# Attention's second half on eight cores: queries, scaling and output of three quarters by turns, and the output bias added by TensorE

## The edit

The second half of attention becomes four stages: in stage t, TensorE, ScalarE and VectorE do for each of 8 steps a group of queries of quarter t+2, one broadcast and scaling of quarter t+1, and half a chunk of output of quarter t. Quarters 0 and 1 have their queries ahead of it. Qf has three buffers instead of two, and x1r four instead of six. The bias is no longer added by GpSimd: GpSimd splits it once into three bf16 parts (`bo3`), and a ninth matmul of each output group adds them. Mw is made through two pairs of banks instead of one. Two units of the shared expert move from ahead of the ranking to behind it, and the first expert weights are loaded after chunk 11 instead of 8.

```diff
-S_ROUTE = (11, 3)
+S_ROUTE = (11, 1)
...
-    Qf = [at(f"Qf{i}", W3 + 8192 * i, [128, KC, 512], BF16) for i in range(2)]
+    Qf = [at(f"Qf{i}", off, [128, KC, 512], BF16) for i, off in enumerate((W3, W3 + 8192, W3 + 36864))]
     x1r = [at(f"x1r{i}", off, [128, D]) for i, off in
-           enumerate((W3 + 32768, W3 + 36864, W3 + 40960, W3 + 69632, WK + 12288, WK))]
+           enumerate((WK + 12288, WK, W3 + 32768, W3 + 69632))]
     Mw = at("Mw", W3 + 49152, [128, KC, D], BF16)
     KVTbd = at("KVTbd", W3 + 65536, [128, KC, 128], BF16)
-    esel = at("esel", W3 + 67584, [16, KC * 128], BF16)
+
+
+    bo3 = at("bo3", W3 + 67584, [128, D], BF16)
+    sel3 = at("sel3", WK + 19712, [128, 128], BF16)
...
+        def kv_bank(kc):
+
+            return (4, 2)[kc % 2]
...
+                        wait(e, s_ma if n == 0 else s_md, kc - 1)
+                        e.matmul(pb[kv_bank(kc) + n][:, :], KVTbd[:, kc, :], half(wo[:, kc, :], n),
                                  start=True, stop=True).then_inc(s_m, 1)
...
-                    m = e.matmul(pb[4 + n][:, :], Qf[t % 2][:, kc, ch(cc)], half(Mw[:, kc, :], n),
-                                 start=(kc == 0), stop=(kc == KC - 1))
-                m.then_inc(s_o, 1)
-
-            def out_quarter(t):
-                for cc in range(4):
-                    for n in range(2):
-                        out_proj(t, cc, n)
-                        if (cc, n) == (2, 0):
-                            xt(2, 4 * t)
-                        if (cc, n) == (3, 0):
-                            lg(1, 4 * t)
-                            xt(2, 4 * t + 1)
-                        if t == 2 and 2 * cc + n >= 2:
-                            recip_rows(3, 2 * cc + n - 2)
-                lg(1, 4 * t + 1)
-                if t < 2:
-                    denom(t + 1)
-                else:
-                    recip_rows(3, 6)
-                    recip_rows(3, 7)
-
-            def query_quarter(t):
-                for qc in range(KC):
-                    query(t, qc)
-                    if qc >= 2:
-                        recip_rows(t - 1, qc - 2)
-                    if t >= 2:
-                        if qc == 0:
-                            xt(2, 4 * t - 6)
-                        if qc == 2:
-                            lg(1, 4 * t - 6)
-                            xt(2, 4 * t - 5)
-                        if qc == 4:
-                            lg(1, 4 * t - 5)
-                recip_rows(t - 1, 6)
-                recip_rows(t - 1, 7)
-                if t == 3:
-                    denom(3)
+                    e.matmul(pb[4 + n][:, :], Qf[t % 3][:, kc, ch(cc)], half(Mw[:, kc, :], n),
+                             start=(kc == 0), stop=False)
+                e.matmul(pb[4 + n][:, :], sel3[:, :], half(bo3, n), start=False, stop=True).then_inc(s_o, 1)
+
+            def stage(t):
+
+                for i in range(8):
+                    if t + 2 < 4:
+                        query(t + 2, i)
+                    if t + 1 < 4 and i >= 2:
+                        recip_rows(t + 1, i - 2)
+                    out_proj(t, i // 2, i % 2)
+                    if i % 2 and 4 * t + i >= 3:
+                        xt(2, 4 * t + (i - 3) // 2)
+                    if i % 2 == 0 and 4 * t + i >= 4:
+                        lg(1, 4 * t + (i - 4) // 2)
+                if t + 1 < 4:
+                    recip_rows(t + 1, 6)
+                    recip_rows(t + 1, 7)
+                if t + 2 < 4:
+                    denom(t + 2)
...
-            query_quarter(1)
-            out_quarter(0)
-            query_quarter(2)
-            out_quarter(1)
-            query_quarter(3)
-            out_quarter(2)
-            for cc in range(4):
-                for n in range(2):
-                    out_proj(3, cc, n)
-                    if (cc, n) == (0, 0):
-                        xt(2, 10)
-                    if (cc, n) == (0, 1):
-                        lg(1, 10)
-                    if (cc, n) == (1, 0):
-                        xt(2, 11)
-                    if (cc, n) == (1, 1):
-                        lg(1, 11)
-                    if (cc, n) == (2, 0):
-                        xt(2, 12)
-                    if (cc, n) == (3, 0):
-                        lg(1, 12)
-                        xt(2, 13)
+            for qc in range(KC):
+                query(1, qc)
+                if qc >= 2:
+                    recip_rows(0, qc - 2)
+            recip_rows(0, 6)
+            recip_rows(0, 7)
+            denom(1)
+            for t in range(4):
+                stage(t)
             shared(1, 0)
-            lg(1, 13)
-            xt(2, 14)
-            shared(1, 1)
             lg(1, 14)
             xt(2, 15)
+            lg(1, 15)
+            shared(1, 1)
             shared(1, 2)
...
+                query_map(1, qc)
+            for t in range(4):
+                for i in range(8):
+                    if t + 2 < 4:
+                        query_map(t + 2, i)
+                    if i % 2 and 4 * t + i >= 3:
+                        evac(2, 4 * t + (i - 3) // 2)
...
-                    e.wait_ge(s_o, 8 * (t - 1))
+                if t == 2 and qc == 0:
+                    e.wait_ge(s_khl, 2)
+                if t == 3 and qc == 0:
+                    e.wait_ge(s_o, 8)
...
             def resid(c, n):
                 e.wait_ge(s_o, 2 * c + n + 1)
-                e.wait_ge(s_xo, c + 1)
-                e.tensor_tensor(half(x1r[c % 6], n), pb[4 + n][:, :], half(x1r[c % 6], n),
+                e.wait_ge(d_x1r[c % 4], 16 * (c // 4 + 1))
+                e.tensor_tensor(half(x1r[c % 4], n), pb[4 + n][:, :], half(x1r[c % 4], n),
                                 op=ALU.add).then_inc(s_x2, 1)
                 e.wait_ge(s_x2, 2 * c + n + 1)
                 if n == 0:
@@ -1136,32 +1106,25 @@
                         e.wait_ge(s_nx, 32)
                         e.wait_ge(s_ve, 32)
                     e.wait_ge(s_mv, 32 + c - 1)
-                    e.bn_stats(st[c % 2][:, 0, :], half(x1r[c % 6], 0)).then_inc(s_bn, 1)
+                    e.bn_stats(st[c % 2][:, 0, :], half(x1r[c % 4], 0)).then_inc(s_bn, 1)
                 else:
-                    stats(2, c, x1r[c % 6])
-
-            def out_quarter(t):
-                for cc in range(4):
-                    c = 4 * t + cc
-                    resid(c, 0)
-                    if cc:
-                        norm(2, c - 1, x1r[(c - 1) % 6])
-                    if t == 2 and cc >= 1:
-                        q_scale(3, 2 * cc - 2)
-                    resid(c, 1)
-                    if t == 2 and cc >= 1:
-                        q_scale(3, 2 * cc - 1)
-                norm(2, 4 * t + 3, x1r[(4 * t + 3) % 6])
-
-            def query_quarter(t):
-                for qc in range(KC):
-                    query_sum(t, qc)
-                    if qc >= 2:
-                        q_scale(t - 1, qc - 2)
-                q_scale(t - 1, 6)
-                q_scale(t - 1, 7)
-                if t == 3:
-                    recip(3)
+                    stats(2, c, x1r[c % 4])
+
+            def stage(t):
+                for i in range(8):
+                    c = 4 * t + i // 2
+                    if t + 1 < 4 and i >= 2:
+                        q_scale(t + 1, i - 2)
+                    if t + 2 < 4:
+                        query_sum(t + 2, i)
+                    resid(c, i % 2)
+                    if i % 2 == 0 and c:
+                        norm(2, c - 1, x1r[(c - 1) % 4])
+                if t + 1 < 4:
+                    q_scale(t + 1, 6)
+                    q_scale(t + 1, 7)
+                if t + 2 < 4:
+                    recip(t + 2)
...
+            for qc in range(KC):
+                query_sum(1, qc)
+                if qc >= 2:
+                    q_scale(0, qc - 2)
+            q_scale(0, 6)
+            q_scale(0, 7)
+            recip(1)
+            for t in range(4):
+                stage(t)
+            norm(2, 15, x1r[15 % 4])
             s_mul(1, 0)
...
-            def resid_bias(c):
-                e.wait_ge(d_x1r[c % 6], 16 * (c // 6 + 1))
-                e.tensor_tensor(x1r[c % 6][:, :], x1r[c % 6][:, :], bob[:, :], op=ALU.add).then_inc(s_xo, 1)
-
-            for c in range(4):
-                resid_bias(c)
+            e.memset(sel3[:, :], 0.0).then_inc(s_s3, 1)
+            for i in range(1, 4):
+                e.wait_ge(s_s3, i)
+                e.memset(sel3[32 * i:32 * i + 1, :], 1.0).then_inc(s_s3, 1)
+            e.wait_ge(s_s3, 4)
+
+            e.tensor_copy(bo3[32:64, :], bob[32:64, :]).then_inc(s_b3, 1)
+            e.wait_ge(s_b3, 1)
+            e.tensor_copy(bo3[64:128, :], bob[64:128, :]).then_inc(s_b3, 1)
+            e.wait_ge(s_b3, 2)
+            e.tensor_tensor(bob[64:128, :], bob[64:128, :], bo3[64:128, :], op=ALU.subtract).then_inc(s_b3, 1)
+            e.wait_ge(s_b3, 3)
+            e.tensor_copy(bo3[64:128, :], bob[64:128, :]).then_inc(s_b3, 1)
```

(81 more changed lines are left out.)

3 lines of the change are left out of this document (removed).

## What the kernel has to compute

```python
# x: (8, 2048, 1024); each core takes one of the eight
x = x + 0.5 * ffn(layernorm(x))
x = x + attn(layernorm(x))
x = x + 0.5 * ffn(layernorm(x))

def attn(x):                      # 16 heads of 64, no mask
    Q, K = elu(x @ Wq.T + bq) + 1, elu(x @ Wk.T + bk) + 1
    V = x @ Wv.T + bv
    KV = einsum('bshd,bshe->bhde', K, V)
    Z = 1.0 / (einsum('bshd,bhd->bsh', Q, K.sum(axis=1)) + 1e-06)
    return einsum('bshd,bhde,bsh->bshe', Q, KV, Z) @ Wo.T + bo

def ffn(x):                       # 16 experts, top 2, hidden 512; shared expert, hidden 2048
    gates = softmax(x @ Wg.T); scores, inds = top_k(gates, 2); scores /= scores.sum(-1)
    y = sum of the 2 chosen experts' silu(x We_gate) * (x We_up) @ We_down, by score
    return y + sigmoid(x @ Wsg.T) * (silu(x @ Ws_gate.T) * (x @ Ws_up.T) @ Ws_down.T)
```

## The kernel as it stood

| what | value |
|---|---|
| median of 3 runs | 1829.25 us (1828.9 to 1831.02) |
| profiled execution: its time, span of its slowest core (7) | 1817.9 us, 1816.4 us |
| spans of the eight cores | 1771.1 to 1816.4 us |
| mean granted clock of TensorE, core 7 | 0.943 |
| busy: TensorE matmul, VectorE, ScalarE, GpSimd | 87%, 38%, 25%, 34% of the span |
| 940 to 1125 us, mean of one on VectorE: Qf sum (L1106), q_scale (L1125), residual (L1131), statistics (L771, L1139) | 461, 681, 684, 695 ns |
| the same, the reciprocal (L1118), on GpSimd the bias addition (L1468) | 3341, 2343 ns |
| normalization of the same shape from xin, in the first feed-forward | 795 ns |

### One profiled run, no edit

How to read it: one execution, slowest core, us unless ns; L and a number is a source line. 1 busy time by engine, 2 the same in 40 slices (tenths; PEclk the granted TensorE clock), 3 DMA queues, 4 the chain that set the end, 5 groups by cost and what they waited for, 6 DMA issues and landing times.

```text
span 1816.4 us, 25980 instructions; the slowest of 8 cores (1771.1 to 1816.4 us)
## 1 busy us (share of the span) xinstructions
PE 1582.7 (87%) x8570; PEld 746.2 (41%) x8570; DVE 699.2 (38%) x1099; ACT 454.0 (25%) x666; POOL 619.7 (34%) x651
## 2 busy tenths in 40 slices
PE   5979979796998679999887877789998899986999
PEld 3434434343444234444423323344444444442444
DVE  5642212121222127777547665612222222221265
ACT  2312212121222113333353332122222222221100
POOL 3232424332446114443232213133333334443231
PEclk9989989998999699999989988999999999997999
DMA  9965796999698875644252325455989979399696
GB/s 253 190 104 111 150 184 133 195 201 209 123 197 178 177 221 185 185 141 147 54 147 99 115 56 187 91 122 105 200 181 196 197 158 195 98 199 219 199 333 267
DMA packets 100528, 304.38 MB, mean 168 GB/s; under 512 B 39335, under 2 KB 39335, under 8 KB 86576
## 3 DMA queue, kind: packets, MB, share of 16 engines
q0 software_dynamic: 65552, 184.73, 53.6%
q1 hardware_dynamic: 34848, 117.98, 17.9%
HBM read 777.07 MB, written 82.84 MB: 473 GB/s over the span
## 4 chain that ended last, share of the span: by engine, by line
PE 66%; DMA 19%; DVE 6%; issue 4%; ACT 1%; another core or an unknown queue 1%; POOL 1%; DVEq 0%; SPq 0%; ACTq 0%; POOLq 0%
PE pb L436 11%; PE pb L337 10%; PE pb L342 10%; DMA xg<-xn_d,tok 10%; PE pb L387 7%; PE pb L371 7%; PE pb L365 7%; DMA wup<-WuA,idx 6%; PE pb L449 3%; PE pb L460 3%; PE pb L499 2%; PE pb L353 2%; PE pb L551 1%; DMA xin<-x_in 1%
## 5 line engine op out<-in xcount | busy, mean ns | idle before, releaser
L337 PE MATMUL pb<-xnT,ss 128*128 128x512 bf16 x1024 | 247.9, 386 | 2.2 <-issue 1.9
L342 PE MATMUL pb<-xnT,ss 128*128 128x512 bf16 x1024 | 242.5, 380 | 7.6 <-DVE hsh L801 7.6
L1252 POOL DMA_INDIRECT wdn<-WdA,idx x94 | 92.9, 989 | 446.9 <-PE pb L387 441.5
L371 PE MATMUL pb<-wup,xgT 128*128 128x512 bf16 x752 | 192.2, 402 | 39.7 <-DMA wup<-WuA,idx 39.6
L436 PE MATMUL pb<-wsd,hsh 128*128 128x512 bf16 x1024 | 223.6, 379 | 1.7 <-DVE xin L1050 1.7
L365 PE MATMUL pb<-wgt,xgT 128*128 128x512 bf16 x752 | 186.6, 393 | 31.6 <-DMA wgt<-WgA,idx 23.0
L801 DVE TENSOR_TENSOR hsh<-ssg,pb 128x512 bf16<-128x512 bf16 x128 | 88.0, 687 | 322.6 <-PE pb L342 298.5
L1006 DVE TENSOR_TENSOR ht<-sg,pb 128x512 bf16<-128x512 bf16 x94 | 64.6, 687 | 343.2 <-PE pb L371 288.2
L387 PE MATMUL pb<-wdn,hT 128*128 128x512 bf16 x752 | 188.3, 396 | 2.7 <-DVE hT L1016 2.7
L665 ACT ACTIVATE ssg<-pb 128x512 bf16<-128x512 f32 x128 | 76.5, 597 | 418.9 <-PE pb L337 327.4
L342 PEld LDWEIGHTS pb<-xnT,ss 128*128 128x128 bf16 x1024 | 99.8, 98 | 130.0 <-issue 10.8
(11 more groups left out here) (195 smaller groups left out, 1747.2 us busy)
## 6 DMA issues: line engine op xcount, KB each, us to landing
y_d<-ysb SPq DMA_DIRECT2D x94, 512.0 KB
xin<-x_in SPq DMA_DIRECT2D x32, 512.0 KB, 13.5
ss<-Ss_d POOLq DMA_DIRECT2D x32, 512.0 KB
xn_d<-xn_tok SPq DMA_DIRECT2D x32, 256.0 KB, 9.1
wsd<-Wsd_d POOLq DMA_DIRECT2D x8, 1024.0 KB
x_d<-xin SPq DMA_DIRECT2D x16, 512.0 KB, 5.5
x1r<-x_d SPq DMA_DIRECT2D x16, 512.0 KB, 6.4
x_d<-x1r SPq DMA_DIRECT2D x16, 512.0 KB, 2.7
```

The source lines that it names most:

```text
L337: m = e.matmul(pb[6][:, :], ss[j % 4][:, ch(kc)], xnT[:, kc, t * 512:(t + 1) * 512], start=(kc == 0), stop=(kc == KC - 1))
L342: m = e.matmul(pb[7][:, :], ss[j % 4][:, ch(8 + kc)], xnT[:, kc, t * 512:(t + 1) * 512], start=(kc == 0), stop=(kc == KC - 1))
L371: m = e.matmul(pb[1][:, :], xgT[:, kc, :], half(wup[l], kc), start=(kc == 0), stop=(kc == KC - 1))
L1252: e.indirect_dma_start(out=dst[:, :], out_offset=None, in_=table[:, :], in_offset=bass.IndirectOffsetOnAxis(ap=idx[:, b:b + 1], axis=0), b ...
```

## Measured

The kernel now needs 1.7% less time.

The kernel after takes 1798.63 us in the median against 1829.25 before. One of its four executions was disturbed and is left out of the ratio, which is 0.9827 with a 95% interval of 0.9807 to 0.9846: 28 to 35 us less. The forecast was 1792 us, range 1776 to 1815.

The account below looks back on a forecast made before the run. It took TensorE to bound the first two attention stages and VectorE the third. Terms 35 (stage) + 4 (Mw) - 2 (reciprocal) + 3 (shared units) - 3 (x1 loads) = 37 us saved, giving 1792 us, range 1776 to 1815.

Parts of the forecast that it names:

- 39 + 39 + 26 + 21 = 125 us: First to last output matmul of attention: first two stages at TensorE's pace, 39 us each, then 26 and 21, 125 in all.
- The step that sized the gain: From the first output matmul, the 160 us before the shared expert's first matmul become 125, so 35 us saved.
- the third stage: Third stage of attention's second half: VectorE sets the pace, 8 x 3.25 = 26 us.
- 110 us of TensorE's work at full speed and 50 of waiting: First output to first shared expert matmul, 160 us before: about 50 not TensorE work, query and output groups 84, others some 26.
- The normalization at 0.80 us: VectorE's normalization in attention: 2.0 us on average beside GpSimd's bias addition, 0.8 once that addition goes.
- The waits that it named at the handovers: Attention before: query quarters wait 12.1 us for VectorE's scaling and 10.9 for the reciprocal; output waits 11.3 for the scaling.
- The saving by Mw's two pairs of banks: Ahead of the first output matmul: making Mw through two pairs of banks saves about 4 us more.
- the reciprocal of quarter 1: Ahead of the attention stage: this reciprocal costs 2 us.
- Two more units of the shared expert behind the row list: After the row list: two more shared units may cover a few us of the experts' start, +3 in the sum.
- The forecast's way to no gain: Attention stages: in-order queues couple, 5.9 us per half chunk, stages 47, 47, 35, 35, about 1832 us; same 0.03, slower 0.04.
- The late load of x1 with only four buffers: At chunk 11 the last x1 load meets the expert weights: up to 5 us back, -3 in the sum.

## Review

### Why the prediction was right, and in what it was wrong

**Main cause.** The kernel became 1.7% faster (0.9827, 0.9807 to 0.9846) because the stretch from the first to the last output matmul of attention went from 160.0 to 128.5 us. Most of it is the end of one collision. In the kernel before, GpSimd's addition of the bias (2.34 us) ran just as VectorE normalized a chunk, and stretched that from 0.80 to about 2.5 us; the output quarters ran at VectorE's 5.7 us per chunk. With the bias alone moved to TensorE, in the old order, a chunk took 3.9 to 4.3 us (core 1) and the stretch 137.2; with additions on GpSimd put back that nobody waited for, it was 154.2. So 17 us are contention, shown with an addition that was shorter (1.89 us, twelve times) than the real one.

No run separates the other 6 us to 160, but the trace of the kernel before shows two parts. A chunk took 5.74 us beside additions of 2.34, against 5.28 beside those of 1.89. And once a bias addition waited for its load of x1, and with it the reciprocal deviation next in GpSimd's queue and VectorE (core 7, kernel before):

```profile
1099.34 2.34 POOL L1468 TENSOR_TENSOR x1r<-x1r,bob 128x1024 f32<-128x1024 f32 x1 [6.94 <-DMA x1r<-x_d]
...
1102.69 2.75 DVE L789 TENSOR_SCALAR xn_tok<-x1r,mv,rs 128x1024 bf16<-128x1024 f32 x1 [5.53 <-POOL rs L1238]
```

The last scaling came late by that, and TensorE's output behind it waited 9.0 us, against 3.6 with the additions that nobody waited for.

**What the interleaving brought.** On top of that, 9 us (137.2 to 128.5). Little of it is idle time of TensorE (13.9 to 12.0 us on core 1, where the stretch was 136.9 and 127.9); busy time fell by 7 us, at a granted clock of 0.92 in the old order and 0.96 in the new one (0.97 on the chip of the old order's run, with two shared units put back). In the old order TensorE pauses at the end of a query quarter (0.9, 1.8 and 1.1 us, one after another, for the scaling), and the matmuls behind that take longer: eight output matmuls took 3.57 us there instead of 1.73, at a granted clock of 0.50, which is 1.2 GHz of 2.4 (core 1, old order with TensorE's bias; window, length, busy us of TensorE, its weight loads, VectorE, ScalarE and GpSimd, granted clock, DMA share, GB/s):

```profile
1001.70:1005.30 3.60, 3.59 (x9) 1.29 (x10) 0.00 (x0) 0.00 (x0) 0.00 (x0) 0.50 0.00 0
```

**The gains don't add up.** The interleaving with GpSimd's bias gave 17 us (143.1), the bias alone 23, both together 32, not 40. Both end the same collision: in the new order VectorE does other work between statistics and normalization, and even with twelve additions on GpSimd that nobody waited for the normalization took 0.80 us in the median and the stretch 129.7. What the interleaving with the old bias still lost was mainly another thing: GpSimd's additions waited 60.8 us for loads of x1, the reciprocal deviations behind them came late, and TensorE's transposes waited 20.4 us for the normalization (4.8 in the kernel after).

**Step by step.** The forecast read the stage as 39 + 39 + 26 + 21 = 125 us, from TensorE's 4.5 us per half chunk and VectorE's 3.7; it took 40.7, 38.3, 27.4 and 22.2 us on core 7, with half chunks of 4.1 to 4.6 us in the second stage. The step that sized the gain, about 35 us in this stretch, was right to 4 us, by the mechanism that it named: the engine with most to do sets the pace. Only in the third stage, which it gave to VectorE, was neither engine full (VectorE busy 23.3 us, TensorE 22.9, of 27.4). It counted 110 us of TensorE's work at full speed and 50 of waiting; the profile before has 120.6 busy at a granted clock of 0.87 and 39.7 idle. The clock had no term in the sum, though 5 of the 32 us gained on core 7 are busy time. The normalization at 0.80 us was right too, though the forecast put it to the missing addition alone and the order does it as well. The waits that it named at the handovers (scaling and reciprocal), 34 us of them, fell to 5.2 at broadcast and output, while those of the denominators rose from 1.0 to 6.0; but in the old order with TensorE's bias the 34 had already fallen to 17, so half of what looked like a fault of the order was VectorE being late.

**Matrix Mw.** The saving by Mw's two pairs of banks, less the reciprocal of quarter 1 that now comes ahead of the stage, was put at 4 - 2 = 2 us; from the first query to the first output matmul it was 55.6 us before and 53.4 after. No run tells the two terms apart.

**What was mis-sized.** Two more units of the shared expert behind the row list were to gain 3 us; the stretch from the last output to the first expert matmul got 6 us longer instead (65.0 to 71.0; 69.3 in a second run). On core 1 the 6.2 us more are 3.4 of idle time and 2.8 of busy time, at a granted clock of 0.93 instead of 0.95. The idle time is in the last chunk, whose transpose and logits now come with nothing between them: 3.3 us of waits. With the two units put back the stretch was 68.0 us in the median, and other runs with them moved had 67.3 and 69.3, so what the move itself does is not resolved; the 3 us gained are not to be seen. On core 7 there was also a standstill of VectorE while the expert loads were issued:

```profile
1136.37 0.69 DVE L769 TENSOR_TENSOR hsh<-ssg,pb 128x512 bf16<-128x512 bf16 x1 [2.77 <-PE pb L350]
...
1148.40 0.69 DVE L769 TENSOR_TENSOR hsh<-ssg,pb 128x512 bf16<-128x512 bf16 x1 [11.35 <-remote]
```

Before it was 7.2 us on that core, and 7.4 when the kernel after ran again; cores 0 to 3 had none in either kernel. Its cause stays open. This term, +3 in the forecast and -6 or -4 measured, is the largest miss: 31.5 us from the stage, 2.2 from what lies ahead of it and 6 lost behind it make 28, against 37 forecast and 31 measured.

**The rival.** The forecast's way to no gain, that the in-order queues couple, so that each half chunk waits 5.9 us for query, map, sum and residual, didn't happen: half chunks took 4.1 to 4.6 us, the next query group runs while ScalarE maps the last one, and it is VectorE that waits for the maps (24.4 us from 930 to 1120 us on core 7), not TensorE. The late load of x1 with only four buffers cost VectorE 2.2 us on core 7, inside the 5 allowed.

### What to carry to other kernels

Where an elementwise operation takes two or three times what the same shape takes elsewhere in the trace, look at what GpSimd runs at that moment before you rearrange the pipeline: here moving 16 small additions off GpSimd was worth 23 us alone and the new order 17. Give the freed work to an engine with room for it, and keep operations that wait for a load out of the queue in which short, urgent ones stand. When two remedies act on one collision, test each alone; their gains don't add up (23 and 17, together 32).

### What was not expected of the hardware

- A VectorE tensor-scalar operation (128x1024, float32 in, bf16 out) that began during a GpSimd addition (128x1024, float32) ended 0.54 to 0.56 us after that addition, in all 23 cases on core 7 of two runs: 1.96 and 2.61 us beside additions of 1.89 and 2.33 us, 0.80 us alone. The addition kept its length. Where the normalization had begun first, it kept its 0.80 us and the addition got longer: 2.36, 2.48, 2.59 and 2.85 us instead of 2.34, with 0.14, 0.27, 0.39 and 0.63 us of the normalization still to go (new order with GpSimd's bias, core 7). It looks as if whichever begins second waits:

```profile
1069.06 0.80 DVE L755 TENSOR_SCALAR xn_tok<-x1r,mv,rs 128x1024 bf16<-128x1024 f32 x1
1069.23 2.85 POOL L1422 TENSOR_TENSOR x1r<-x1r,bob 128x1024 f32<-128x1024 f32 x1 [3.47 <-DMA x1r<-x_d]
```

- By the Trainium skill (VectorE: DVE Perf Modes, section "Mode 2×_2P — use both read ports for one tensor") such an operation can read its one tensor through both SBUF read ports and so make two results per cycle. By the Trainium skill (GPSIMD Engine Reference, section "Key points") GpSimd shares its SBUF interfaces with VectorE and contends with VectorE instructions in a mode of two ports and with those of two SBUF inputs. These traces agree on which operations are hit; the mode itself is not in them.
- Not all of VectorE is hit. Beside an addition that nobody waits for the query sum, with two SBUF inputs, took 1.09 us instead of 0.43 and ended 0.28 us after it. The residual, with one input in PSUM, kept 0.69 us in the midst of an addition of 2.35 (at 1089.85 us, new order with GpSimd's bias, core 7).
- The clock moved with the pauses: 0.86 granted over the stretch in the old order with GpSimd's bias, 0.92 with TensorE's bias, 0.96 interleaved (core 1). TensorE had 32 matmuls more in the last than in the first and was busy 5.5 us less.
